# Order of the four partition-group transfers in each row tile of the adjacency matrix

## What was changed

The four transfers of a row tile are built as before, by the same function with the same sources, destinations and semaphore. They are issued in the order of groups 0, 2, 1, 3, so partitions 0 to 31, 64 to 95, 32 to 63, 96 to 127.

```diff
             for t in range(T):
-                for dst, src in a_dmas(t):
+                tile = a_dmas(t)
+                for g in (0, 2, 1, 3):
+                    dst, src = tile[g]
                     sp.dma_start(dst, src).then_inc(a_in[t], 16)
```

## The program it belongs to

```python
def reference(x, adj, W1, W2, W3):
    A2 = adj @ adj
    A3 = A2 @ adj
    f = (adj @ x @ W1 + A2 @ x @ W2 + A3 @ x @ W3) / 3.0
    return _layernorm(x + f, axis=-1)
```

## Where the time went without the edit

| what | value |
|---|---|
| time, median of 3 runs | 79.46 us (79.3 to 79.59) |
| span of the profiled execution | 77.9 us |
| PE busy | 67.2 us, 86% |
| DVE busy | 51.8 us, 66% |
| ACT busy | 38.6 us, 50% |
| A transfers on the SyncE queue | 44, issued from 3.2 to 28.5 us |
| issue to landing of one, min / median / max | 4.0 / 10.8 / 13.2 us |
| first transpose of a tile of A starts | 10.16 us |
| tenth transpose starts / eleventh starts | 37.91 / 39.78 us |

### Its profile

How to read it: one execution, slowest core, us unless ns; L and a number is a source line. 1 busy time by engine, 2 the same in 40 slices (tenths; PEclk the granted TensorE clock), 3 DMA queues, 4 the chain that set the end, 5 groups by cost and what they waited for, 6 DMA issues and landing times.

```text
span 77.9 us, 1359 instructions
## 1 busy us (share of the span) xinstructions
PE 67.2 (86%) x472; PEld 63.1 (81%) x472; DVE 51.8 (66%) x123; ACT 38.6 (50%) x78; POOL 18.2 (23%) x41
## 2 busy tenths in 40 slices
PE   3949999999999999596699999999999999998000
PEld 1309899999999999486599999999999999997000
DVE  3802874834689938476899557994279888877900
ACT  6104507336558880834868655999349623112300
POOL 5696002100020222112022422434730003003020
PEclk9999999999999999999999999999999999999985
DMA  0999999999999999999600000000000001203321
GB/s 18 259 226 226 213 221 215 223 235 226 223 229 230 222 224 228 228 221 233 133 10 4 0 0 0 0 0 4 8 0 0 0 0 41 61 0 89 88 55 40
DMA packets 9190, 9.02 MB, mean 116 GB/s; under 512 B 1090, under 2 KB 9118, under 8 KB 9182
## 3 DMA queue, kind: packets, MB, share of 16 engines
q1 hardware_dynamic: 8862, 8.61, 52.7%
q0 software_dynamic: 320, 0.31, 1.7%
HBM read 8.22 MB, written 0.69 MB: 114 GB/s over the span
## 4 chain that ended last, share of the span: by engine, by line
PE 39%; SPq 26%; DMA 16%; issue 6%; DVE 3%; ACT 2%; POOL 1%; POOLq 1%
PE bank L543 36%; SPq L217 23%; DMA a_nat<-in_adj_dram 16%; SPq L213 2%; DVE a_turned L341 2%; ACT a_t L266 2%; PE bank L506 1%; PE bank L507 1%; POOL out_dram L259 1%; POOLq L44 1%; SPq L214 1%; DVE t_sb L398 0%; DVE y_sb L390 0%; DVE stats L410 0%; DVE moments L414 0%
## 5 line engine op out<-in xcount | busy, mean ns | idle before, releaser
L543 PE MATMUL bank<-v_even,a_t 128*128 128x256 f32 x242 | 31.9, 287 | 2.3 <-ACT a_t L266 2.3
L543 PEld LDWEIGHTS bank<-v_even,a_t 128*128 128x128 f32 x242 | 30.4, 195 | 3.1 <-ACT a_t L266 3.1
L341 DVE STREAM_TRANSPOSE a_turned<-a_nat 128x1408 f32<-128x1408 f32 x11 | 18.0, 1640 | 5.0 <-DMA a_nat<-in_adj_dram 4.9
L266 ACT ACTIVATE a_t<-a_turned 128x1408 fp32r<-128x1408 f32 x11 | 15.2, 1378 | 8.8 <-DVE a_turned L341 8.8
L543 PE MATMUL bank<-v_odd,a_t 128*128 128x256 f32 x121 | 17.1, 283 | 0.0
L543 PEld LDWEIGHTS bank<-v_odd,a_t 128*128 128x128 f32 x121 | 15.7, 192 | 0.0
L366 DVE TENSOR_REDUCE u_sb<-bank 128x128 f32<-128x256 f32 x22 | 8.7, 407 | 6.2 <-PE bank L543 6.1
L255 POOL TENSOR_TENSOR v_odd<-u_sb,v_odd 128x128 fp32r<-128x128 f32 x11 | 5.1, 466 | 27.0 <-ACT v_odd L299 27.0
L518 PEld LDWEIGHTS bank<-w_pair,x_t 128*128 128x128 f32 x44 | 9.5, 332 | 0.4 <-issue 0.4
L518 PE MATMUL bank<-w_pair,x_t 128*128 128x128 f32 x44 | 9.6, 416 | 0.0
L273 ACT ACTIVATE low_out<-a_nat 128x704 bf16<-128x704 uint16 x12 | 9.3, 779 | 0.1
(11 more groups left out here) (40 smaller groups left out, 45.2 us busy)
## 6 DMA issues: line engine op xcount, KB each, us to landing
a_nat<-in_adj_dram SPq DMA_DIRECT2D x27, 176.0 KB, 9.8
a_nat<-in_adj_dram SPq DMA_DIRECT2D x9, 149.0 KB, 10.4
a_nat<-in_adj_dram SPq DMA_DIRECT2D x6, 132.0 KB, 11.6
x_sb<-in_x_dram SPq DMA_DIRECT2D x3, 176.0 KB, 2.9
out_dram<-y_sb SPq DMA_DIRECT2D x5, 64.0 KB
out_dram<-y_sb SPq DMA_DIRECT2D x5, 48.0 KB
a_nat<-in_adj_dram SPq DMA_DIRECT2D x2, 111.8 KB, 11.7
x_sb<-in_x_dram SPq DMA_DIRECT2D x1, 144.0 KB, 3.5
```

Of the source, the lines that this page charges most:

```text
L266: nc.scalar.activation(a_t[:, t, :, :], a_turned[:, t % NT, :, :], ACT.Copy).then_inc(at_ready, 1)
L341: nc.vector.transpose(a_turned[:, t % NT, :, :].rearrange("p s (h r) -> p h s r", r=Q), a_nat[:, t, :, :].rearrange("p h (s c) -> p h s c" ...
L543: mm = nc.tensor.matmul(ps, a_t[:, t, s, :], v[p][:, s, :, :].rearrange("p h f -> p (h f)"), start=(p == 2 and s == 0), stop=(s == T - 1))
```

## Timing with the edit

Faster: a run takes 3.2% less time than it did.

The changed kernel takes 77.87 us (median of 4 runs, 76.86 to 78.17) against 79.53 us before (4 runs, 79.3 to 79.73), so it is faster. The ratio of the comparison is 0.9684 with a 95% interval of 0.9623 to 0.9745; it rests on the faster two of the four runs, while the medians of all runs give 77.87/79.53 = 0.979. The profiled execution took 77.73 us, with a span of 75.9 us (before: 77.9).

The account below looks back on a forecast made before the run. The load of A was taken to bound the kernel until its last tiles are in; a 4% higher rate saves 1.2 us of load, of which about 1.1 us reaches the end: 79.46 - 1.1 = 78.4 us, range 77.1 to 79.7 us.

Parts of the forecast that it names:

- The bound: Until the last tiles of A are in, the load bounds the kernel; the last chain waits for a tile until 35.64 us.
- Read order as a danger: Load of A: reads no longer walking through neighbouring columns fall to 213 GB/s, adding 2.0 us, 81.4 us; slower 0.15.
- the size of the rate: Load of A: rate rises from the mean to the best slice, 235/226 or 4%, 1.2 us over 32 us.
- the overlap of neighbouring transfers: DMA queue: neighbouring transfers overlap as the 16 engines are not in step; taken to be small.
- the limit on the gain: TensorE idle before the tiles at 32.66, 35.74 and 38.75 us, 2.3 us together; an earlier load wins no more.
- The predicted time: Whole kernel: about 1.1 us reaches the end, 79.46 - 1.1 = 78.4 us; faster 0.58, within 0.3% 0.27.

## Looking back

### Why the prediction was right in its direction and too small in its size

**The bound.** The prediction said that TensorE waits for tiles of A late in the load, and that a faster load is worth something only as far as those waits go. That was right. The runs show it in the start of the ninth tile's transpose and of the step behind the last product. Each row is one trace; the second and fourth have the new order for the reads or the writes alone:

| what differs from the kernel before | GB/s, 10 to 32 us | ninth transpose, us | behind last product, us |
|---|---|---|---|
| nothing | 225 | 35.64 | 69.22 |
| new order of the reads alone | 225 | 35.59 | 69.15 |
| up to four transfers in a row to one half | 218 | 36.54 | 70.25 |
| new order of the writes alone | 244 | 33.53 | 66.87 |
| the whole change | 245 | 33.44 | 67.23 |
| the whole change, a second execution | 242 | 33.77 | 67.13 |
| the change but for the first tile | 258 | 32.54 | 66.47 |
| the same, a second execution | 249 | 33.62 | 66.98 |

**The main cause** is the order of the writes. Two transfers to partitions 0 to 63 and then two to 64 to 127 moved 225 GB/s; alternating the halves moved 245 GB/s, and TensorE's waits for tiles of A went from 2.3 us to none, or to 0.5 us at most in the other traces with alternating writes. With the writes alone reordered the kernel took 77.59 us against 80.09 us on the same chip; with the reads alone reordered it took 79.67 us. Before the change the load, and not the start of TensorE, set the end: with the reads alone reordered TensorE was 1.15 us behind at the third tile, and yet the end did not move. What in the order of the writes counts is not settled. The half is one way to put it; another is that fewer transfers go to the group of 32 partitions next to that of the transfer ahead (three of four before, one of four with the change). No run separates the two.

The Trainium skill, "SBUF — State Buffer", section "Door 1: The DMA port swizzle", says that partitions 0 to 31 and 0 to 63 reach the same eight of sixteen ports, and gives about 218 GB/s as the limit of eight ports. The traces agree as far as they go: 218 GB/s with runs of up to four transfers to one half, and more the oftener the halves change. That ports are the mechanism is the page's reading; the runs show the effect of the order and no port. The page's section "Can I just issue two DMAs to hit both halves?" measured only 6% more for two transfers at a time, one to each half, than for a single one; here alternation gave 9% over runs of two (245/225) and 12% over runs of four (245/218).

**Read order as a danger.** The prediction's strongest way to a slower kernel was that the reads no longer walk through neighbouring columns of the same rows, which was to give 213 GB/s and 81.4 us. That fell: with the new reads and the old writes the rate stayed at 225 GB/s.

**The step that failed: the size of the rate.** The prediction took the overlap of neighbouring transfers to be small, without a row for it. So it let the rate rise from the mean to the best slice of before, 235/226 or 4%, and the 32 us of load shorten by 1.2 us. The rate rose by 9% (225 to 245 GB/s), which by the same sum is 32 x (1 - 225/245) = 2.6 us, and the ninth tile was transposed 2.2 us earlier (33.44 against 35.64). A best slice under the old order is no bound for the new one: it is still a mixture in which half of the neighbours go to one half.

**The second size that was off: the limit on the gain.** The prediction added up TensorE's idle rows of 0.80, 0.78 and 0.71 us to 2.3 us as the most that could be won. From start to start, the steps were 3.00, 3.08, 3.01 and 2.27 us where a step without a wait is 2.04 us, so the late tiles cost 3.2 us. Three things lie between the two: idle time is counted from modelled ends, 0.16 us late each time (a product's record is 0.28 us long, and the next starts 0.12 us after it); the 11 products behind each of the three waits took 1.58 us and not 1.48; and 0.13 us before the tile at 41.02 us is listed as no wait. This limit did not shape the forecast, since 1.2 us lay under it.

**Why 2.0 us and not 3.2.** In the changed kernel's trace none of the 3.2 us was left, but the end came 2.0 us earlier. TensorE waited for x until 6.69 us (before: 5.91), and was 1.30 us behind at 24.12 us (before: 22.82). Without this lag at most some 0.6 us more would have been won, since the load brought the ninth tile only 2.2 us earlier: its copy ended at 36.50 us (before: 38.70), and TensorE took it at 37.08 us, 0.6 us after it was ready. In a second execution of the same program TensorE began 0.55 us earlier, waited 0.5 us for a tile and ended 0.1 us earlier. The late x does not follow from the order: TensorE began at 6.69 and 6.14 us with the whole change, and at 6.71 and 6.20 us with the first tile in the old order. The 1.30 us are 0.78 us of later start and 0.5 us in the 22 products of the first two tiles (from 19.74 to 22.82 us before, from 20.52 to 24.12 us after). The products before these start 0.21 us apart and those behind them 0.12 us apart; the pace changed within the 22, later in the changed kernel's trace. Why is not shown.

**The predicted time** was 78.4 us, 1.1 us or 1.4% under before, in a range of 77.1 to 79.7 us. Measured were 77.87 us, 1.7 us under the 79.53 us of the kernel before beside it, and 3.2% by the ratio of 0.9684; the two traces differ by 2.0 us in span. The time lay in the range, but the gain was forecast at less than half of that ratio's. The path was right, and the rate was the term that was too small.

### What to carry to other kernels

Where a load is made of many transfers to 32 partitions each on one queue, the order of their destinations is worth a look: alternating between partitions 0 to 63 and 64 to 127 adds no byte and no transfer, and gave 9% more rate here than pairs. It moved the time because TensorE waited for the last tiles. When such waits are gone, more rate is worth nothing more, so look again at what ends last. Count what a wait costs from start to start of equal steps against a step with no wait, not from the idle numbers alone.

### What the runs showed of the hardware that was not expected

- A DMA share of 1.09 to 1.10 in every stretch, at 218, 225, 245 and 258 GB/s alike: the busy share of the DMA engines does not tell how fast they move.
- The rate under alternation differs between executions: 245 and 242 GB/s for one program, 258 and 249 GB/s for another, against 225 in both traces whose writes went in pairs. One guess is that the 16 DMA engines are out of step by different amounts. The trace has a semaphore signal of each engine for each transfer, 64 for a tile; for engines in step they would spread over some three transfers, 2.1 us at 245 GB/s. Between the first and the last of them lay 3.4 us at 245 GB/s, 2.6 us at 242, 3.2 us at 258 and 3.3 us at 249 (the tiles that landed from 13 to 25 us). So the engines are out of step, and by different amounts in two executions of one program, but the rate does not follow this spread. Why the rates differ stays open.
- TensorE's pace early in the kernel differs between executions. The first transposes of x took 421 ns each in the changed kernel's first trace and 273 ns in its second, and the 22 products of the first two tiles 3.77 and 4.08 us. The granted clock does not tell this pace: from 20 to 22 us both traces have 11 matmuls, at 1.00 (the level of 2.4 GHz) in the first and at 0.50 (1.2 GHz) in the second. The step behind the last product came at 67.23 and 67.13 us.

```profile
20.00:22.00 2.00, 2.00 (x11) 2.00 (x10) 1.57 (x2) 1.09 (x2) 0.00 (x0) 1.00 1.11 249
```

```profile
20.00:22.00 2.00, 2.00 (x11) 2.00 (x11) 0.47 (x2) 1.38 (x1) 0.00 (x0) 0.50 1.10 245
```
